# Attention softmax pipeline: transposes, value products and evictions one step further behind the scores

## The diff under test

The transposes in step `m` are those of step `m - 3`, and so are the copies to `s_pt`; value products run at `m = 4k + 7` instead of `4k + 6`, and their evictions on VectorE at `4k + 8` instead of `4k + 7`. `s_p` has four buffers, and the exponential waits for the transposes of four steps before in place of three. The scaling on VectorE stays one step behind. Arithmetic and instruction counts stay the same.

```diff
-    s_p = sb("s_p", [128, 3, 640], BF16, O_Q + 8192)
-    s_pt = sb("s_pt", [128, 2, 5, 4, 128], BF16, O_Q + 12032)
+    s_p = sb("s_p", [128, 4, 640], BF16, O_Q + 8192)
+    s_pt = sb("s_pt", [128, 2, 5, 4, 128], BF16, O_Q + 13312)
...
-            if 2 <= m < 258:
-                it = m - 2
+            if 3 <= m < 259:
+                it = m - 3
                 nb = key_blocks(it // 4 % 16)
                 e.wait_ge(at_nm, it + 1)
...
-                        s_p[:, it % 3, b * 128:(b + 1) * 128], id_bf[:, :])
+                        s_p[:, it % 4, b * 128:(b + 1) * 128], id_bf[:, :])
                 mm.then_inc(at_tr, 1)
             for part in todo[1:]:
                 dense(*part)
-            if m >= 6 and (m - 6) % 4 == 0 and m - 6 < 256:
-                k = (m - 6) // 4
+            if m >= 7 and (m - 7) % 4 == 0 and m - 7 < 256:
+                k = (m - 7) // 4
...
-                e.tensor_scalar(s_p[:, it % 3, 0:w], s_p[:, it % 3, 0:w],
+                e.tensor_scalar(s_p[:, it % 4, 0:w], s_p[:, it % 4, 0:w],
                                 rsum[:, it % 2:it % 2 + 1], None,
                                 ALU.mult).then_inc(at_nm, 1)
-            if m >= 7 and (m - 7) % 4 == 0 and m - 7 < 256:
-                k = (m - 7) // 4
+            if m >= 8 and (m - 8) % 4 == 0 and m - 8 < 256:
+                k = (m - 8) // 4
...
-        for m in range(258):
-            if m >= 2:
-                it = m - 2
+        for m in range(259):
+            if m >= 3:
+                it = m - 3
                 quad = it // 4
                 nb = key_blocks(quad % 16)
                 e.wait_ge(at_tr, it + 1)
...
-                if m >= 3:
-                    e.wait_ge(at_tr, m - 2)
-                e.activation(s_p[:, m % 3, 0:w],
+                if m >= 4:
+                    e.wait_ge(at_tr, m - 3)
+                e.activation(s_p[:, m % 4, 0:w],
                              PSf[:, m % 2 * 1024:m % 2 * 1024 + w],
                              AF.Exp, bias=negmax[:, m % 2:m % 2 + 1],
```

## The computation

```python
h = _layernorm(x) * (1 + ca) + sa
x = x + ga * attn(h, Wq, Wk, Wv, Wo)
h = _layernorm(x) * (1 + cb) + sb
x = x + gb * ffn(h, gate_w, up_w, down_w, ...)      # I = 6144, weights rounded to fp8
# attn: 16 query heads, 4 key heads, head width 128, blocks of 512 tokens:
allowed = jnp.where(c < WIN, c > r, c - WIN <= r)    # 512 keys back, causal
scores = jnp.where(allowed, einsum(q, kcat) * scale, NEG)
attn = softmax(scores, axis=-1)
out = einsum(attn, vcat)
```

## The kernel as it stood

| | value |
|---|---|
| timed runs | 2727.87, 2770.59, 3152.78 us (median 2770.59) |
| the profiled execution's own time | 2731.26 us |
| its span on the slowest core | 2729.7 us |
| TensorE busy | 2615.7 us (96%) |
| VectorE busy | 1631.6 us (60%) |
| ScalarE busy | 834.3 us (31%) |
| granted TensorE clock, mean over the cores | 0.989 to 0.992 |
| first to last use of `s_p` | 254.9 to 740.0 us |

### One profiled run, no edit

How to read it: one execution, slowest core, us unless ns; L and a number is a source line. 1 busy time by engine, 2 the same in 40 slices (tenths; PEclk the granted TensorE clock), 3 DMA queues, 4 the chain that set the end, 5 groups by cost and what they waited for, 6 DMA issues and landing times.

```text
span 2729.7 us, 43626 instructions; the slowest of 8 cores (2720.9 to 2729.7 us)
## 1 busy us (share of the span) xinstructions
PE 2615.7 (96%) x14884; PEld 1269.1 (46%) x14884; DVE 1631.6 (60%) x2551; ACT 834.3 (31%) x1545; POOL 250.6 (9%) x439
## 2 busy tenths in 40 slices
PE   2699999999899999999999999999999999999998
PEld 1354555555544444444444444444444444444443
DVE  2444777777866677763444434344354767676764
ACT  0322767777623342222222222222222101111000
POOL 1002000000000000000000000000000122222222
PEclk9799999999999999999999999999999999999999
DMA  9976344319533564736465464655632787879774
GB/s 182 223 145 102 63 82 75 63 32 151 128 145 146 142 97 58 113 58 69 52 66 63 56 71 46 67 60 60 100 50 35 228 223 218 237 203 248 214 192 134
DMA packets 91396, 320.70 MB, mean 117 GB/s; under 512 B 12336, under 2 KB 37040, under 8 KB 79536
## 3 DMA queue, kind: packets, MB, share of 16 engines
q0 software_dynamic: 45824, 184.68, 43.6%
q1 hardware_dynamic: 45360, 133.25, 14.8%
HBM read 425.98 MB, written 89.13 MB: 189 GB/s over the span
## 4 chain that ended last, share of the span: by engine, by line
PE 91%; DVE 2%; issue 2%; ACT 2%; DMA 2%; another core or an unknown queue 1%; DVEq 0%; SPq 0%; ACTq 0%; POOLq 0%
PE PSf L962 63%; PE PSf L844 8%; PE PSf L835 7%; PE PSf L943 2%; PE PSf L928 2%; PE PSf L810 2%; PE PSf L819 2%; PE PSf L906 2%; DMA xs<-x 1%; PE PSf L731 1%; ACT s_p L1833 1%; PE PSf L767 1%; PE PSf L916 0%; DMA ws<-wmod 0%
## 5 line engine op out<-in xcount | busy, mean ns | idle before, releaser
L962 PE MATMUL PSf<-s,tw 128*128 128x512 bf16 x1536 | 362.8, 379 | 0.0
L962 PE MATMUL PSf<-h2b,gu 128*128 128x512 bf16 x1536 | 362.8, 379 | 0.0
L962 PE MATMUL PSf<-h2b,tw 128*128 128x512 bf16 x1536 | 355.3, 379 | 3.0 <-DVE h2b L1402 3.0
L1451 DVE TENSOR_TENSOR PSf<-PSf,p5s 128x512 f32<-128x512 f32 x128 | 89.0, 696 | 310.8 <-ACT PSf L1869 310.7
L1883 ACT ACTIVATE sy<-PSf,gsus 128x512 bf16<-128x512 f32 x192 | 131.4, 687 | 458.3 <-PE PSf L962 255.1
L962 PEld LDWEIGHTS PSf<-h2b,tw 128*128 128x128 bf16 x1536 | 150.1, 98 | 183.6 <-issue 3.7
L962 PEld LDWEIGHTS PSf<-h2b,gu 128*128 128x128 fp8e4 x1536 | 150.3, 98 | 181.2
L962 PEld LDWEIGHTS PSf<-s,tw 128*128 128x128 bf16 x1536 | 150.3, 98 | 181.2
L1853 ACT COPY PSf<-PSf 128x512 f32<-128x512 f32 x128 | 73.0, 570 | 516.4 <-PE PSf L962 516.4
L844 PE MATMUL PSf<-wos,at 128*128 128x512 bf16 x1024 | 226.1, 379 | 0.0
L1358 DVE TENSOR_REDUCE negmax<-PSf 128x1 f32<-128x640 f32 (+4 forms) x256 | 188.3, 736 | 49.5 <-PE PSf L916 47.9
(11 more groups left out here) (130 smaller groups left out, 3255.7 us busy)
## 6 DMA issues: line engine op xcount, KB each, us to landing
f<-fz SPq DMA_DIRECT2D x64, 768.0 KB, 10.2
yt<-y POOLq DMA_DIRECT2D x128, 256.0 KB, 7.0
y<-yt POOLq DMA_DIRECT2D x128, 256.0 KB, 6.5
wb<-wmod POOLq DMA_DIRECT2D x12, 2048.0 KB, 15.8
fz<-fst SPq DMA_DIRECT2D x192, 128.0 KB, 3.8
x1c<-x SPq DMA_DIRECT2D x16, 1024.0 KB, 4.8
y<-x1c SPq DMA_DIRECT2D x16, 1024.0 KB, 3.8
gu<-gw POOLq DMA_DIRECT2D x48, 256.0 KB, 9.8
```

The source lines that it names most:

```text
L962: mm = e.matmul(bank(b), w[kc], act[kc], start=(begin and kc == 0), stop=(end and kc == last), skip_group_check=True)
L1451: e.tensor_tensor(bank(1 + 4 * i), bank(1 + 4 * i), p5s[:, i, :], ALU.add).then_inc(wx_d, 1)
```

## Forecast, written ahead of the run

TensorE was taken to bound attention. Savings of 8.2 and 3.8 us, 12 us in all, off an undisturbed 2727.9 to 2731.3 us gave 2718 us, range 2704 to 2738 us.

## Timing with the edit

Run time stayed within half a per cent, up by 0.43%.

The changed kernel is slower by a little: its time is 1.0043 of the kernel before, with a 95% interval of 1.0027 to 1.0058. That is 12 us more; the lowest times of the two are 2740.6 us and 2727.87 us. The time lies outside the predicted range of 2704 to 2738 us. The ratio leaves out disturbed executions, in which one die had a much lower granted clock.

A forecast was written before the change was run, and what follows sets the result against it.

The forecast's parts named there:

- The transposes' wait for the normalisation, 8.2 us, goes: Attention, TensorE: a whole step more, 1.9 us, should remove 18 waits for the normalisation, the longest 1.3 us; 8.2 us off.
- The eviction of the value product on VectorE no longer falls into the step of a query eviction, so half of the scores' 7.5 us goes: Attention, scores waiting for exponentials 25 times: undelayed transposes and separated VectorE evictions (745 and 682 ns) should save 3.8 us.
- The strongest way to the other side: short column steps lose their cover as the product leaves them, 2755 us: Modulation-column steps: scores meet unfinished exponentials, 0.4 us more at each of 64 products, 26 us; no separate chance given.
- At most 17.12 us of idle time can be won by order: Attention, 255 to 742 us: TensorE is busy 469.88 of 487.00 us, so better order can win only its idle time, 0.6%.

## Review

### Why the prediction was wrong

The main cause of the measured outcome: the change moved the value products and their evictions one step, from remainders 2 and 3 to remainders 3 and 0 of the step number divided by four, against a plan of dense work that repeats every 16 steps and did not move with them. In the blocks of 16 steps that hold modulation columns, a product then no longer covered ScalarE's copy out of the transposes' bank, and an eviction held up VectorE just ahead of the shortest steps. With the products and evictions alone moved in the kernel before, it took 1.0068 of its time (1.0045 to 1.0091), slower as the change is (1.0043). With the three-step lag kept and they alone put back at their former remainders, it took 0.9984 (0.995 to 1.0018). So the longer lag isn't what cost.

- *The transposes' wait for the normalisation, 8.2 us, goes.* It went, as forecast, but the gain was put too high. With the longer lag alone, products and evictions at their former remainders, attention from the third block of 16 steps on took 419.9 us where it had taken 423.8: 3.9 us won, as the scores' wait for exponentials rose from 7.5 to 12.1 us. In the changed kernel part of the wait also came back as another, as the transposes' wait for ScalarE's copy out of their only PSUM bank grew from 1.0 to 4.3 us. Before, a value product (1.03 us of matmuls) stood between two sets of transposes in step 2 of each block of 16 and hid that copy. The forecast counted the 1.0 us and did not ask what kept it so small. With the dense work of step 3 put ahead of its transposes, that step fell from 3.26 to 2.60 us in the block looked at, and by 6.1 us over ten blocks.
- *The eviction of the value product on VectorE no longer falls into the step of a query eviction, so half of the scores' 7.5 us goes.* This is the step that failed, and in sign. It holds in the three blocks without modulation columns, where a query tile ends every fourth step; they got 1.0 us shorter each. In eleven of the twelve with columns the query tiles end in steps 3, 6, 9 and 12. There the move took the meeting of the two evictions from step 3 to step 12, ahead of three short steps, and delayed the reduction, the exponential and the scores two steps later. The scores' wait for exponentials rose from 7.5 to 19.4 us, where 3.8 us were to go; 12.1 us of it are there with the longer lag alone. With that eviction alone one step later, the kernel took 0.9997 of the time before (0.9969 to 1.0025). The forecast looked at the plain kind of block and applied it to all.
- *The strongest way to the other side: short column steps lose their cover as the product leaves them, 2755 us.* The place was right, and the mechanism mostly not. With the eviction moved and the product left where the change had put it, the four steps around the columns took 7.05 us, against 7.51 us in the changed kernel, and 6.84 us with the longer lag and both in their former places. So VectorE's order cost 0.46 us there, and 0.21 us at most are the product's place on TensorE, not 0.4 us at each of 64 products.
- *At most 17.12 us of idle time can be won by order.* No run contradicts it; the best one, the changed kernel with the eviction one step later and the dense work of step 3 ahead of the transposes, won 6 us. But the forecast priced waits at their length only, and not the clock that can fall behind them. On the slowest core, the granted clock fell to half in four stretches between 290 and 740 us, where there had been none. At 1.4 to 1.5 us each they make some 6 of the 12 us. The Trainium skill, "TensorE: Matmul & The Clock Gate", section "What's actually happening", says that a monitor sets the ratio by how busy the array has been recently; the trace agrees, with a granted clock of 0.50 after TensorE was busy for 2.42 of 4.80 us.

The sum closes on core 7, the slowest, whose attention grew from 484.1 to 494.9 us. From the third block on it is 432.6 - 423.8 = 8.8 us, of which the four stretches are 5.8 us and 3.0 us are left for order; on core 1, with one stretch, it is 4.4 us, which leaves 2.9 us. The 3.0 us are 6.9 us lost by the new places less the 3.9 us that the longer lag wins alone (419.9 us on core 7 too). The first two blocks add 2.0 us; both kernels have half-clock stretches in them, and what of it is order was not separated.

Busy shares hid this: TensorE's is 96% of the span before and after. The Trainium skill, "Perfetto Trace Analysis", section "Identifying the Most-Contended Engine", calls matmul busy time a poor measure of the distance to the limit and names weight-load time beside it. No run here sets the two apart. Between 255 and 742 us on core 1, weight loads were 272.67 us before, 269.51 us after, and 275.09 us with both the eviction and the dense work of step 3 moved; matmul busy time goes the same way, 469.88, 462.99 and 474.00 us. In the last case the window also holds 20 us past attention.

### What to carry to other kernels

A software pipeline that is interleaved with other work has two parameters, the lag and the phase against that work. A change of lag changes both, so undo one of them before judging the other; here lag 3 loses 12 us at one phase and nothing at another. Before moving a block of work, list for each engine what stands beside it in every kind of step of the plan, not in the average one: a small wait may be small because the block covers it. Where scratch has only one buffer, as the transposes' PSUM bank here, two writes that come closer than the reader needs cost a wait (0.50 us in step 3), and the shortest step decides. And where the slowest of several cores counts, look at the clock of all of them.

### What the hardware showed that was not expected

Waits of under a microsecond each can be enough for the clock to fall where they gather in short steps. On core 7 of the changed kernel the scores waited 0.35 and 0.48 us at columns, TensorE was busy 3.17 of 4.00 us, and then the granted clock was 0.50 of full speed. They need not be: core 1 had the same 3.17 of 4.00 us at the same steps and kept its full clock. What decides between the two is not shown.

The eight cores run the same program, yet in the changed kernel their attention took from 490.4 to 498.3 us, with between one and five half-clock stretches after 290 us. So 3 us of order from the third block on became 8.8 us on core 7, and the metric takes the slowest core. Before, seven of eight cores lay between 483.9 and 485.3 us and one at 481.2 us.
